# Layer 2's first two quarters and the state inputs as pairs of 64-column tiles

## What was changed

In quarters 0 and 1 of layer 2, each product of 128 weight columns becomes two products of 64 columns, in the lower and the upper half of the array's columns, with the same moving data. The state inputs of batches 1 to 7 are cut in the same way. Two semaphores are counted in other units, since both halves now report their end. The sums are the same ones, over the same terms.

```diff
--- before.py
+++ after.py
@@ -299,14 +299,14 @@
         pow2 = sig("pow2", 1, start=-1)
 
         pe_t1 = sig("pe_t1", NF)
-        pe_sd = sig("pe_sd", 3)
+        pe_sd = sig("pe_sd", 4)
         pe_u = sig("pe_u", 2 * NF)
         pe_g = sig("pe_g", 2 * NF)
         pe_so = sig("pe_so", NF)
         pe_out = sig("pe_out", NT)
         pe_t2 = sig("pe_t2", NF)
         pe_f1 = sig("pe_f1", NPAIR)
-        pe_f2 = sig("pe_f2", NPAIR)
+        pe_f2 = sig("pe_f2", NPAIR, 2)
         pe_f3 = sig("pe_f3", 2)
         pe_text = sig("pe_text", 1)
         text_lo = sig("text_lo", 1)
@@ -513,11 +513,11 @@
                        scale=mix_scale[:, f, 1:2], bias=mid_bias[:, f:f + 1]).then_inc(mid_ok.sem, 1)
 
             def gate_state(n):
-                wait(act, pe_sd, n, 1)
+                wait(act, pe_sd, n, 2)
                 act_fn(dec[:], Bk[SD:P, 0, 0:S], ACT.Sigmoid, bias=col_bd).then_inc(gates.sem, 1)
                 act_fn(xs[:], Bk[0:SD, 0, 0:S], ACT.Tanh, bias=col_bsin).then_inc(gates.sem, 1)
                 for half, (lo, hi) in enumerate(SEL_TOKENS):
-                    wait(act, pe_sd, n, 2 + half)
+                    wait(act, pe_sd, n, 3 + half)
                     rows = slice(half * SD, (half + 1) * SD)
                     act_fn(sel[:, lo:hi], Bk[rows, 1, 0:hi - lo], ACT.Sigmoid, bias=col_bsel[rows]).then_inc(gates.sem, 1)
 
@@ -1243,8 +1243,11 @@
 
                 for k in range(NF):
                     wait(pe, mix, n, k + 1)
-                    last = mm(Bk[:, 0, 0:S], w_sd[:, k], mixT[:, k], start=(k == 0), stop=(k == NF - 1))
-                last.then_inc(pe_sd.sem, 1)
+                    for half in range(2):
+                        rows = slice(half * SD, (half + 1) * SD)
+                        sd = mm(Bk[rows, 0, 0:S], w_sd[:, k, rows], mixT[:, k], start=(k == 0), stop=(k == NF - 1))
+                        if k == NF - 1:
+                            sd.then_inc(pe_sd.sem, 1)
                 for k in range(NF):
                     for half, (lo, hi) in enumerate(SEL_TOKENS):
                         sel_mm = mm(Bk[half * SD:(half + 1) * SD, 1, 0:hi - lo], w_sel[:, k], mixT[:, k, lo:hi],
@@ -1258,7 +1261,7 @@
                 project_part(Bk[:, 0, 0:S], w_sd, 0, 0)
                 project_part(A[:, 0, 0:S], w_i, 0, 0)
                 wait(pe, mix, 0, 2)
-                project_part(Bk[:, 0, 0:S], w_sd, 0, 1).then_inc(pe_sd.sem, 1)
+                project_part(Bk[:, 0, 0:S], w_sd, 0, 1).then_inc(pe_sd.sem, 2)
                 for k in range(NF):
                     for half, (lo, hi) in enumerate(SEL_TOKENS):
                         sel_mm = mm(Bk[half * SD:(half + 1) * SD, 1, 0:hi - lo], w_sel[:, k], mixT[:, k, lo:hi],
@@ -1347,6 +1350,13 @@
                                     k == 0, k == NF - 1)
                 last.then_inc(pe_f1.sem, 1)
 
+            def pairs(dst, w, lo, k):
+
+                for part in (r0h, r0l):
+                    last = [mm(dst[half * SD:(half + 1) * SD], w[:, k, lo + half * SD:lo + (half + 1) * SD], part[:, k, 0:S],
+                               start=(part is r0h and k == 0), stop=(part is r0l and k == NH - 1)) for half in range(2)]
+                return last
+
             def layer2(n, q):
                 if q == 0:
                     wait(pe, r0l_ok, n, 2)
@@ -1361,9 +1371,16 @@
                                 pe.wait_ge(w_ready[1], k + 1)
                                 if k % 2 == 0:
                                     wait(pe, r0l_ok, n, k // 2 + 1)
-                            last = both(LAYER2[q][:, m, 0:S], w1[:, k, lo:lo + P], k, r0h, r0l,
-                                        k == 0, k == NH - 1)
-                last.then_inc(pe_f2.sem, 1)
+                            if q < 2:
+                                last = pairs(LAYER2[q][:, m, 0:S], w1, lo, k)
+                                if m == 1 and k == NH - 1:
+                                    for product in last:
+                                        product.then_inc(pe_f2.sem, 1)
+                            else:
+                                last = both(LAYER2[q][:, m, 0:S], w1[:, k, lo:lo + P], k, r0h, r0l,
+                                            k == 0, k == NH - 1)
+                if q >= 2:
+                    last.then_inc(pe_f2.sem, 2)
 
             def layer3(n, tiles, ks):
```

## What the kernel has to compute

```python
# mixer, on normalized and mixed tokens (Wsin, Wd, Wsel: 256 x 64; Wi, Wg: 256 x 256)
u = tanh(mixed @ Wi + bi)
x_state = tanh(mixed @ Wsin + bsin)
decay = sigmoid(mixed @ Wd + bd)
select = sigmoid(mixed @ Wsel + bsel)
# state = decay * state + (1 - decay) * x_state, along the tokens
y = select * states @ Wso + bso
g = sigmoid(mixed @ Wg + bg)
out = (g * y + (1 - g) * u) @ Wout + bout
# feed-forward (k0: 512 x 1024, k1: 1024 x 1024, k2: 1024 x 256, signs)
h = relu(s0 * (concat([x, -x]) @ k0)) * 2
h = relu(s1 * (h @ k1)) * 2      # layer 2
h = s2 * (h @ k2)
```

## Where the time went without the edit

| | before |
|---|---|
| time, median (lowest to highest) | 337.81 us (337.47 to 338.24) |
| profiled execution, its time / its span | 337.51 / 335.7 us |
| TensorE products (PE) busy, count | 330.7 us (98%), 2348 |
| TensorE weight loads (PEld) busy, count | 232.7 us (69%), 2348 |
| VectorE busy | 269.0 us (80%) |
| ScalarE busy | 155.0 us (46%) |
| granted TensorE clock | 1.0 |
| share of TensorE in the chain that ended last | 82%, and 10% issue |

### Its profile

The page is one execution under the profiler, slowest core; times in us unless marked ns, Lnnn a source line. Parts: engine busy times, 40 slices in busy tenths (PEclk is TensorE's granted clock), DMA queues, the critical chain, the costliest instruction groups (busy, mean ns, idle before and its releaser), DMA issues.

```text
span 335.7 us, 6279 instructions
## 1 busy us (share of the span) xinstructions
PE 330.7 (98%) x2348; PEld 232.7 (69%) x2348; DVE 269.0 (80%) x596; ACT 155.0 (46%) x272; POOL 30.0 (9%) x49
## 2 busy tenths in 40 slices
PE   8999999999999999999999999999999999999996
PEld 6866675777577865787576865777566875777665
DVE  5898999989997999889997999989998876526122
ACT  4488856067504662258504663067512644034110
POOL 5301200020001100110001100101001100000000
PEclk9999999999999999999999999999999999999999
DMA  7950041003300122001400123001200000001001
GB/s 212 315 139 0 3 123 45 0 1 100 110 0 0 45 73 95 0 3 59 148 0 0 41 63 103 0 0 41 74 0 2 15 27 0 3 0 43 0 2 41
DMA packets 15661, 16.16 MB, mean 48 GB/s; under 512 B 2375, under 2 KB 13859, under 8 KB 15639
## 3 DMA queue, kind: packets, MB, share of 16 engines
q1 hardware_dynamic: 15257, 15.52, 14.7%
q10 hardware_dynamic: 382, 0.34, 0.3%
HBM read 9.96 MB, written 2.73 MB: 38 GB/s over the span
## 4 chain that ended last, share of the span: by engine, by line
PE 82%; issue 10%; DMA 3%; DVE 2%; POOL 1%; SPq 1%; ACT 0%; POOLq 0%; DVEq 0%
PE psQ L1316 21%; PE psQ L1317 21%; PE psQ L1374 7%; PE psB L1237 5%; PE psB L1309 5%; PE psA L1237 4%; PE psQ L1325 2%; PE psA L1200 2%; PE psQ L1385 2%; PE psB L1246 2%; DMA img<-in_x_dram 2%; PE psA L1299 2%; DMA seam<-gray 1%; PE psB L1250 1%; PE psB L1317 1%
## 5 line engine op out<-in xcount | busy, mean ns | idle before, releaser
L1316 PE MATMUL psQ<-r0h,w 128*128 128x333 f16 x512 | 145.7, 304 | 0.1
L1317 PE MATMUL psQ<-r0l,w 128*128 128x333 f16 x512 | 145.7, 304 | 0.0
L541 ACT ACTIVATE r<-psQ 128x666 f16<-128x666 f32 x32 | 23.2, 724 | 104.4 <-PE psQ L1317 104.4
L1316 PEld LDWEIGHTS psQ<-r0h,w 128*128 128x128 f16 x512 | 49.5, 97 | 26.3 <-issue 3.7
L741 DVE SCALAR_TENSOR_TENSOR edge<-gray,taps,edge 128x512 f32<-128x512 f32 x96 | 67.1, 746 | 0.2
L1317 PEld LDWEIGHTS psQ<-r0l,w 128*128 128x128 f16 x512 | 49.5, 97 | 23.2
L961 DVE SCALAR_TENSOR_TENSOR r<-psQ,r 128x666 f16<-128x666 f32 x32 | 27.3, 853 | 30.1 <-ACT r L541 29.5
L1374 PE MATMUL psQ<-w,r 128*128 128x256 f16 x224 | 26.7, 272 | 0.0
L443 POOL TENSOR_TENSOR rs<-var,neg_half 128x3 f32<-128x3 f32 x7 | 8.6, 1235 | 184.6 <-DVE var L935 184.6
L1374 PEld LDWEIGHTS psQ<-w,r 128*128 128x128 f16 x224 | 21.7, 98 | 2.9
L541 ACT ACTIVATE r0h<-psQ 128x666 f16<-128x666 f32 x24 | 17.4, 726 | 10.0 <-PE psQ L1317 6.0
(11 more groups left out here) (174 smaller groups left out, 486.7 us busy)
## 6 DMA issues: line engine op xcount, KB each, us to landing
img<-in_x_dram SPq DMA_DIRECT2D x7, 768.0 KB, 5.2
gray<-gray SPq DMA_DIRECT2D x12, 225.8 KB
out_dram<-outb SPq DMA_DIRECT2D x7, 256.0 KB
k_raw<-in_L_ffn_k_dram SPq DMA_DIRECT2D x1, 1024.0 KB, 6.5
w_in<-in_w_pack_dram SPq DMA_DIRECT2D x1, 704.0 KB, 7.8
h<-in_txt_dram SPq DMA_DIRECT2D x8, 77.0 KB
out_dram<-outb SPq DMA_DIRECT2D x7, 77.0 KB
img<-in_x_dram SPq DMA_DIRECT2D x4, 128.0 KB, 2.8
```

Of the source, the lines that this page charges most:

```text
L541: act_fn(dst[:, 2 * q:2 * q + 2, 0:S], src[:, :, 0:S], ACT.Relu).then_inc(done.sem, 1)
L1316: mm(dst, lhs, high[:, k, 0:S], start=first, stop=False)
L1317: return mm(dst, lhs, low[:, k, 0:S], start=False, stop=last)
```

## A guess before measuring

TensorE was taken to bound the kernel; 1.3 us for switches of tile shape and 0.2 us for the issue rate gave 337.8 + 1.5 = 339.3 us, range 336.6 to 343.0.

## On the chip

The edit hardly moved the run time (+0.38%).

The kernel went from 337.75 us to 338.98 us (medians of 8 runs each), 1.23 us or 0.38% slower; ratio 1.0038, 95% interval 1.0028 to 1.0047. (The 337.81 us of the first table is one of the kernel before's 8 runs; their median is 337.75.)

A forecast was written before the change was run, and what follows sets the result against it.

The forecast's parts named there:

- That TensorE is the bound, at the full clock: Where the change acts, TensorE is busy 98% of the span at 2.4 GHz; only its gains or losses count.
- That a pair costs what a full product costs: Layer 2: two 64-column tiles side by side should cost about one full product, 142 ns today.
- That the state inputs gain nothing: State inputs: each full-width record already took 280 ns, the same as a pair, so cutting them gains nothing.
- The count of changes: First switch moves ahead of layer 2, one added ahead of mixer output: 0.15 us in seven batches; two in the last.
- The size of the way in: Switch into pairs ahead of layer 2: perhaps 0.05 us cheaper than the selection's 0.15 us, through the lighter f16 load.
- The new way out: Added switch out of pairs, ahead of the mixer output: an estimated 0.2 us.
- The allowance for the issue rate: Layer 2: one load and product every 71 ns, near the limit; 0.5 ns on each of 512 pairs, 0.2 us.
- side-by-side tiles hide each other's changeover: Layer 2: pairs fall from 142 to 139 ns, 1.5 us back, f16 switches almost free: 336.4 us; faster had chance 0.27.
- an issue limit near 75 ns: Layer 2: strongest way further up, 512 pairs at 150 ns, 4 us more; slower overall had chance 0.53.

## Review

### Why the prediction was right, and where its terms were off

The main cause of the 1.23 us is that TensorE changes its tile shape more often: once more in each of the six middle batches (0.86 us together), twice more in the last (0.23 us) and twice more in the first (0.15 us). Each change stalls it for 0.1 to 0.2 us, and TensorE sets the end. The forecast was 1.5 us more, 339.3 us in a range from 336.6 to 343.0; measured were 338.98 us. Such a range would have held most outcomes, so the terms say more than the hit.

- **That TensorE is the bound, at the full clock: right, but for batch 0.** With every second product group of two quarters in the other shape, 128 ways into the pairs and 128 out, the kernel took 365.77 us against 337.79, 0.22 us for an in and out: the stalls came through to the end. Only in batch 0, where TensorE waits for other work anyway, did one vanish: the way in ahead of quarter 0 cost nothing, as the products behind it waited until the same moment, 6.09 us after the batch's start, in both kernels.
- **That a pair costs what a full product costs: right.** Thirty pairs of layer 2 came every 142.0 ns, as full products do. Splitting halves the columns but not the moving data: both halves stream the same 333 tokens, so two half-width products side by side do one full product's work in one full product's time. With quarter 3 alone as pairs and with quarters 2 and 3, six batches took 231.92 us each time, though the second kernel has 192 more pairs in them.
- **That the state inputs gain nothing: right.** They take 1.12 us either way. Their being pairs matters for their neighbours alone: put back as full products between pairs, they made the kernel 341.46 us, 2.5 us over the changed one, for a way out of the pairs (0.20 us) and a way in (0.15 us) in seven batches.
- **The count of changes: right for seven batches, by luck for the first.** The selection fell from 0.71 to 0.56 us because the change of shape in front of it went; it came back in front of layer 2's quarter 0. The one behind quarter 1, ahead of the f32 mixer output, is new. With quarter 1 alone put back to full products, the kernel took 338.02 us (ratio to the kernel before 0.9999 to 1.0017): most of the loss was gone. The forecast took batch 0 to be like the six behind it, 0.15 us more. Its mixer output does not follow pairs; instead the full-width transposes between quarters 0 and 1 got a way out and a way in, 0.29 us together, less 0.16 us given back by the state inputs and the selection. That this, too, came to 0.15 us was luck.
- **The size of the way in: off, and it cancelled.** The way into the pairs was to be 0.05 us cheaper ahead of an f16 load than ahead of an f32 one. It costs 0.12 us ahead of quarter 0 (0.09 to the first pair, 0.03 after it) against 0.14 ahead of the selection, so the weights' type makes little difference. The new way out was estimated at 0.2 us and costs 0.17 (0.11 before the mixer output starts, 0.06 in it). Two errors of 0.03 us cancelled, again by luck, and the net was 0.14 us a batch where 0.15 was forecast.
- **The allowance for the issue rate: not there.** 0.2 us of the forecast 1.5 were for pairs that come a little late, at one load and one product every 71 ns. In 64 such records on end no pair came late, within the 0.3 ns a pair that the rows resolve. Without this term the sum is 1.3 us; 1.24 was found in the trace.
- **The rivals.** That side-by-side tiles hide each other's changeover, so that pairs fall to 139 ns, did not happen. Nor did an issue limit near 75 ns show.

Quarter 3 alone as pairs cost 1.33 us where 1.9 had been expected. In batch 0 its in and out cost nothing, as a wait of 0.27 us for VectorE behind it took them up; in the six middle batches they cost 0.205 us and not 0.24, as the text products behind them ran 0.03 us faster. Not settled: no run tells why those ran faster. How much of a stall is the array running empty and how much the weight load that could not run ahead was not separated either.

### What to carry to other kernels

On a TensorE that is never idle, count the changes of tile shape in the order of its products, and price each at 0.10 to 0.20 us; splitting a full-width product into two halves side by side gains nothing by itself. It pays only where it makes the shape of two neighbours the same without moving the border elsewhere: here the state inputs as pairs are worth 2.5 us once the products on both sides of them are pairs. A run of one shape should therefore end where the shape has to change anyhow, as at the state output here. The kernel with only quarter 0 and the state inputs as pairs did that in its middle batches: they took 0.02 us less each than before the change, no more. And look for waits: a stall that falls just ahead of one can cost nothing.

### What the runs showed of the hardware

- Loading 64 columns of f16 weights into half the array took longer (109 ns) than loading 128 into the whole (97 ns), in the groups of the kernel after:

```profile
L1356 PEld LDWEIGHTS psQ<-r0h,w 128*64 128x64 f16 x512 | 29.2, 109 | 12.1 <-issue 5.3
L1319 PEld LDWEIGHTS psQ<-r0h,w 128*128 128x128 f16 x256 | 24.8, 97 | 12.1 <-issue 0.7
```

  The Trainium skill ("TensorEngine Tiling (Array Packing)", Restrictions) says that column tiling disables Fast Weight Load, a quicker way of loading weights. The two means agree with that in direction; no run here shows that it is the cause. The loads stay hidden behind 142 ns products all the same, two of them at a time.
- TensorE took a weight load and a product every 71 ns, 64 times in a row, and 128 times with quarters 2 and 3 as pairs (9.20 us, the way in included), without falling behind.
- A stall at a change of shape shows neither as a wait nor as idle time of the products, whose recorded durations overlap; it shows as idle time of the weight loads with the releaser "issue", and as a start-to-start distance of 0.24 us where 0.14 is normal.
